# Graph network in four layers: joint set-up, the first dense part in pairs of groups, and one norm moved from DVE to ACT

## The chip, the cores and the metric

One core of a Trainium2 chip runs the whole program. The metric is the device time of one execution in microseconds (us). The engines are PE (TensorE, matmuls and transposes), DVE (VectorE), ACT (ScalarE), POOL (GpSimd, here the powers and the indirect DMAs) and SP (SyncE, which issues the ordinary DMAs). Each engine works through its own queue in the order in which the program was written, and waits on semaphores for the others.

## The reference

The input is a table `x` of 50000 nodes with 128 features, 12500 edges (`src`, `dst`, sorted by `dst`) and an edge feature table. Four layers follow one another, each on a normed copy of `x` and added to it (cut to what matters here):

```python
for layer in (L0, L1, L2, L3):
    h = jnp.maximum(_layernorm(x, axis=-1), 0.0)
    x = x + layer(h, edge_index, ...)

# L0: attention over the edges and a loop of each node to itself
xp = (h @ W).reshape(N, H, D)
alpha = leaky_relu(a_src[src] + a_dst[dst], 0.2)
e = exp(alpha - segment_max(alpha, dst)[dst]); w = e / (segment_sum(e, dst)[dst] + 1e-16)
z = segment_sum(xp[src] * w, dst) + bias
L0 = 0.5 * z + 0.7 * (z * sigmoid(z))
# L1: relu([h, segment_sum(edge_attr, dst)] @ W1 + b1) @ W2 + b2
# L2: leaky_relu(((h + segment_sum(h[src], dst)) / (1 + count)) @ W.T + b)
# L3: two attention convolutions (4 heads of 64, then 1 of 128) with leaky_relu
```

`_layernorm` is `(x - mean) / sqrt(var + 1e-5)` over the 128 features.

## The kernel before

**Two kinds of work.** A node that no edge ends at depends only on its own row. So a dense part computes all 50000 rows as if there were no edges, in 98 groups of 512 rows (a tile is 128 partitions x 4 rows x 128 features; `TG` is 4). A sparse part computes the rows at which edges end, in 25 units of 500 edges (126 partitions x 4 x 128), and stores its results past the end of the same tables. The program has a set-up, and then three passes between barriers. In the first, `dense_first` (tiles `da_...`: layers 0, 1 and 2 of all rows) runs beside a chain of three sparse flows: `project_ends` (`p_...`: gather the rows of both ends of an edge, norm and project them), `edge_softmax` (`q_...`) and `layers01` (`l_...`: layers 0 and 1 at the edges). Passes two and three are not touched.

**The order of the work.** A flow is written as stages of one group or unit per engine. `PLAN` gives for each flow a start, a period and an offset for each stage. `paced` yields the stages by their place in this planned time, `start + n * period + offset`, and `together` merges the flows of one engine by those places. The places are no clock: they fix only the order in each engine's queue, and semaphores do the rest. In the plan of before a group of the dense part comes every 11.08, a unit of `project_ends` every 22.15 from 99.6 on, the softmax from 723.84 on, a unit of `layers01` every 16.62 from 834.5 on.

**A group of the dense part**, with the lines of the profile: SP loads `da_x` (L460). For each of three layers DVE takes the moments in two instructions (`pair_stats`, L414), turns them into variance plus epsilon (`var`, L617: 4 values a partition), POOL raises it to -0.5 (`rstd`, L484, `ALU.pow` against a tile `half`), and then

- layers 0 and 2: DVE makes the shift -mean * rstd (`layer_shift`, L72), and ACT norms in four instructions of 128 x 128 with scale and bias (`norm_rows`, L78);
- layer 1: DVE norms by itself in four instructions (`layer_norm`, L66).

PE transposes (L565), ACT copies out of PSUM (L518), PE multiplies, and ACT and DVE finish the layer (L536, L639, L646; L541, L652; L546, L84, L662). Each layer has one PSUM tile, so that the transposes of layer 1 for the next group wait until L652 has read the last one.

**POOL's queue** in the first pass holds the three powers of each group, 200 gathers of `project_ends` (L1431, eight a unit), then the remap (`remap_some`): 100 indirect DMAs into the table `pos` (L489) and 100 out of it into `e_at` (L496), five per group from group 54 on (`"map": (54, 5)`), and the two powers of each unit of `layers01` (L1610).

**A unit of `layers01`**: DVE weights the two message tiles (L1734, L1738), PE sums over the edges of a node with selection matrices `e_sel` (L1680, L1681; L1693, L1695), where ACT carries one row from each sum to the next (L1625, L1637), ACT and DVE form layer 0's result (L1643, L1746, L1751), DVE takes its moments (L414, L1758), POOL the power `l_rsa`, DVE norms (`norm1`, L66 on `l_h`), PE transposes into `l_pu` (L1703), and so on to layer 1's result, whose norm (`norm2`) is by ACT.

**The set-up** is two blocks with a barrier between. `load_weights`: 20 weight loads by SP (L180), then DVE folds attention vectors into weights and splits the biases in three bf16 parts (L213 to L254), with constants by POOL. `load_edges`: four loads (L927 to L931), then some 50 instructions of DVE for masks and counts, helped by PE and POOL (L982 to L1030), then 25 times a PE spread and a DVE comparison that make `e_sel` (L969, L1033).

Of the kernel before, what the change touches and what calls it, by code (L numbers as in the profile page):

```python
# [107 lines left out]
def load_weights(nc, ctx, a):  # L108
# [30 lines left out]
    with ExitStack() as tmp:  # L139
        w2raw, b0, b1b, b4 = (tmp.enter_context(nc.sbuf_tensor(n, [P, D], F32)) for n in ("w2raw", "b0", "b1b", "b4"))  # L140
        att = [tmp.enter_context(nc.sbuf_tensor(f"att{k}", [P, n], F32))
               for k, n in enumerate((D, D, C3 * P, C3 * P, D, D))]
        prod = tmp.enter_context(nc.sbuf_tensor("prod", [P, 8, C3 * P], F32))
        w2t = tmp.enter_context(nc.psum_tensor("w2t", [P, D], F32))
        lpart = [tmp.enter_context(nc.sbuf_tensor(f"lpart{k}", [3, 1, D + 2], BF16)) for k in range(3)]
        lpartf = [tmp.enter_context(nc.sbuf_tensor(f"lpartf{k}", [3, 1, D + 2], F32)) for k in range(3)]
        lrest = tmp.enter_context(nc.sbuf_tensor("lrest", [3, 1, D + 2], F32))
        lsum = tmp.enter_context(nc.sbuf_tensor("lsum", [3, 1, D + 2], F32))
        part = [tmp.enter_context(nc.sbuf_tensor(f"part{k}", [3, 3, D], BF16)) for k in range(3)]
        partf = [tmp.enter_context(nc.sbuf_tensor(f"partf{k}", [3, 3, D], F32)) for k in range(3)]  # L150
        rest = tmp.enter_context(nc.sbuf_tensor("rest", [3, 3, D], F32))
        parts_sum = tmp.enter_context(nc.sbuf_tensor("parts_sum", [3, 3, D], F32))
        part_step = tmp.enter_context(nc.semaphore("part_step"))
        loaded = tmp.enter_context(nc.semaphore("weights_loaded"))
        ident_step = tmp.enter_context(nc.semaphore("ident_step"))
        prod_ready = tmp.enter_context(nc.semaphore("prod_ready"))
        w2_turned = tmp.enter_context(nc.semaphore("w2_turned"))
        block = tmp.enter_context(nc.Block())

        def rows(ap):  # L160
            return ap.rearrange("(a n) -> a n", a=1).to_broadcast([P, ap.shape[0]])

        loads = [
            (w.w0[:, 0:D], a["L0_gnn_W"]), (w.w1x[:, :], a["L1_gnn_W1"][0:D, :]),
            (w.w1e[:, :], a["L1_gnn_W1"][D:2 * D, :]), (w.w1b[:, :], a["L1_gnn_W2"]),
            (w2raw[:, :], a["L2_gnn_W"]), (w.w3[:, 0:C3 * P], a["L3_gnn_W1"]),
            (w.w4[:, :, 0:D], a["L3_gnn_W2"].rearrange("(c p) n -> p c n", p=P)),
            (b0[:, :], rows(a["L0_gnn_bias"])), (w.b1[:, :], a["L1_gnn_b1"].rearrange("(p a) -> p a", a=1)),
            (b1b[:, :], rows(a["L1_gnn_b2"])), (w.b2[:, :], rows(a["L2_gnn_b"])),
            (b4[:, :], rows(a["L3_gnn_bias2"])),  # L170
        ] + [(w.b3[:, c:c + 1], a["L3_gnn_bias1"][c * P:(c + 1) * P].rearrange("(p a) -> p a", a=1))
             for c in range(C3)] + [
            (t[:, :], rows(a[n].rearrange("h d -> (h d)"))) for t, n in zip(att, (
                "L0_gnn_att_src", "L0_gnn_att_dst", "L3_gnn_att_src1", "L3_gnn_att_dst1",
                "L3_gnn_att_src2", "L3_gnn_att_dst2"))]

        @block.sync
        def _(sp):
            for dst, src in loads:
                sp.dma_start(dst, src).then_inc(loaded, 16)  # L180

        @block.gpsimd
        def _(pool):
            pool.memset(w.half[:, :], -0.5)
            pool.memset(w.ones[:, :], 1.0)
            pool.memset(w.b4_parts[:, :], 0.0)
            pool.memset(w.bias_parts[:, :, :], 0.0)
# [2320 lines left out]
```

## Time and profile before

| | |
|---|---|
| median of 3 runs | 2523.3 us (2521.89 to 2524.61) |
| profiled execution | 2523.88 us, its span 2522.2 us |
| PE busy | 1899.1 us, 75% |
| DVE busy | 1873.4 us, 74% |
| ACT busy | 1550.9 us, 61% |
| POOL busy | 1569.4 us, 62% |
| set-up | 0 to 66 us |
| first pass | 66 to 1187 us |

Busy time counts the instructions of an engine, and not what its queue spends in issuing DMAs or in waiting. The first load of the dense part is issued at 65.57 us, that of the second pass at 1186.5 us, which gives the two bounds. POOL's first gather starts at 68.66 us.

### The profile page before, as it was taken

The numbers are of one execution on the slowest core, as the hardware profiler recorded it, in microseconds if no ns is written. First come the engines' busy times: TensorE is split into PE (matmuls) and PEld (weight loads), VectorE is DVE, ScalarE is ACT, GpSimd is POOL, SyncE is SP. The second block draws the span as 40 slices with busy tenths as digits, with TensorE's granted clock in tenths as the row PEclk, the third lists the DMA queues.
The fourth block names the chain that finished last, engine by engine and source line by source line (L and its number), as shares of the span: only waits on it lengthen the run. The fifth ranks groups of instructions, "written<-read, shape, count | busy, mean of one in ns | idle before, by whom it ended". The sixth has DMA issues, their size and how long they took to land. (4 is left out here: it accounts for less than half of the span.)

```text
span 2522.2 us, 42408 instructions
## 1 busy us (share of the span) xinstructions
PE 1899.1 (75%) x12041; PEld 1558.9 (62%) x12041; DVE 1873.4 (74%) x5168; ACT 1550.9 (61%) x3752; POOL 1569.4 (62%) x1292
## 2 busy tenths in 40 slices
PE   3488888887688888895999789996799999000675
PEld 2376776775566667684877578774488888000553
DVE  5599999999878878793899877769977776202543
ACT  0488888886667777684888777874466665000221
POOL 0888888858888888844888477731211110675587
PEclk9799999998799999997999999998899999555555
DMA  1244555544265455454677556652255544311353
GB/s 27 79 150 149 153 157 152 158 139 81 55 151 140 138 146 141 129 157 129 204 235 232 171 179 195 198 170 89 86 168 158 155 157 124 81 42 30 100 156 99
DMA packets 232922, 344.36 MB, mean 137 GB/s; under 512 B 68279, under 2 KB 86224, under 8 KB 232691
## 3 DMA queue, kind: packets, MB, share of 16 engines
q1 hardware_dynamic: 178291, 303.36, 39.2%
q0 software_dynamic: 54400, 38.30, 7.5%
q8 instruction: 99, 1.62, 0.3%
q14 instruction: 132, 1.08, 0.2%
HBM read 168.31 MB, written 173.55 MB: 136 GB/s over the span
## 5 line engine op out<-in xcount | busy, mean ns | idle before, releaser
L723 POOL TENSOR_TENSOR db_rs<-db_ve,half 128x4 f32<-128x4 f32 x98 | 131.2, 1339 | 424.1 <-DVE db_ve L790 423.0
L78 ACT ACTIVATE da_h<-da_x,da_nm,da_rs 128x128 f32<-128x128 f32 x784 | 322.1, 487 | 103.8 <-DVE da_nm L72 103.7
L484 POOL TENSOR_TENSOR da_rs<-da_ve,half 128x4 f32<-128x4 f32 x294 | 313.0, 1076 | 56.4 <-DVE da_ve L617 53.5
L565 PE MATMUL da_p<-ident,da_h 128*128 128x128 f32 x1176 | 175.5, 288 | 137.8 <-DVE da_x L652 109.6
L565 PEld LDWEIGHTS da_p<-ident,da_h 128*128 128x128 f32 x1176 | 139.3, 148 | 166.5 <-DVE da_h L66 115.9
L414 DVE BATCH_NORM_STATS2 da_st<-da_x 128x6 f32<-128x256 f32 x588 | 223.4, 421 | 8.7 <-DMA da_x<-in_x_dram 6.4
L770 PE MATMUL db_pa<-db_ht,w 128*128 128x512 f32 x392 | 203.2, 644 | 20.5 <-ACT db_ht L738 20.5
L99 PE MATMUL db_pa<-w,db_c1t 128*128 128x130 f32 x1568 | 209.7, 281 | 0.0
L99 PEld LDWEIGHTS db_pa<-w,db_c1t 128*128 128x128 f32 x1568 | 198.6, 197 | 9.2 <-issue 6.4
L518 ACT ACTIVATE da_ht<-da_p 128x512 f32<-128x512 f32 x294 | 169.2, 595 | 43.4 <-PE da_p L565 41.7
L78 ACT ACTIVATE db_h<-db_x,db_nm,db_rs 128x128 f32<-128x128 f32 x392 | 160.7, 484 | 36.1 <-DVE db_nm L72 36.0
L2298 POOL DMA_INDIRECT src<-t,e_at x100 | 120.9, 1209 | 95.8 <-POOLq L403 59.9
L2343 POOL DMA_INDIRECT out_dram<-l_out,e_row x100 | 130.0, 1300 | 73.4 <-issue 71.0
L1853 POOL DMA_INDIRECT l_hs<-t,e_at x100 | 155.6, 1556 | 28.6 <-issue 28.6
L496 POOL DMA_INDIRECT e_at<-pos,e_src x100 | 133.8, 1338 | 37.6 <-issue 37.6
L489 POOL DMA_INDIRECT pos<-e_place,e_row x100 | 127.9, 1279 | 36.1 <-issue 35.0
L1431 POOL DMA_INDIRECT p_xs<-in_x_dram,e_src x100 | 131.2, 1312 | 26.6 <-issue 26.0
L2016 POOL DMA_INDIRECT p_xs<-t,e_at x100 | 129.8, 1298 | 27.9 <-issue 27.6
L1431 POOL DMA_INDIRECT p_xd<-in_x_dram,e_dst x100 | 125.4, 1254 | 28.2 <-issue 27.5
L84 DVE SCALAR_TENSOR_TENSOR db_c1t<-db_c1z 128x1024 f32<-128x1024 f32 x98 | 120.0, 1225 | 23.8 <-ACT db_c1z L745 23.6
L591 PEld LDWEIGHTS da_p<-w2h,da_ht 128*128 128x128 f32 x784 | 115.3, 211 | 35.4 <-issue 31.3
L578 PE MATMUL da_p<-da_ht,w1x 128*128 128x512 f32 x196 | 127.5, 738 | 8.3 <-ACT da_ht L518 8.1
(337 smaller groups left out, 5792.5 us busy)
## 6 DMA issues: line engine op xcount, KB each, us to landing
t<-db_g SPq DMA_DIRECT2D x97, 260.0 KB
da_x<-in_x_dram SPq DMA_DIRECT2D x98, 256.0 KB, 3.3
db_x<-t SPq DMA_DIRECT2D x98, 256.0 KB
t<-da_h SPq DMA_DIRECT2D x97, 256.0 KB
t<-da_x SPq DMA_DIRECT2D x97, 256.0 KB, 3.8
out_dram<-db_out SPq DMA_DIRECT2D x97, 256.0 KB
l_x<-dst_rows SPq DMA_DIRECT2D x50, 224.0 KB
third<-p_vs SPq DMA_DIRECT2D x25, 448.0 KB
```

The source lines that it names most:

```text
L78: last = act.activation(out[:, j, :], x[:, j, :], ACT.Relu, bias=nm[:, j:j + 1], scale=rs[:, j:j + 1])
L99: last = pe.matmul(pa[:, j, 0:D + 2], ct[:, c, j, :], w.w4[:, c, :], start=False, stop=j % 2 == 1 and c == w.C3 - 1)
L414: last = dve.bn_stats(st[:, h, :], x[:, 2 * h:2 * h + 2, :].rearrange("p b n -> p n b"))
L484: pool.tensor_tensor(at(RS, u)[:, :], at(VE, u)[:, :], w.half[:, 0:TG], ALU.pow).then_inc(rstd_ready[k], 1)
L496: pool.indirect_dma_start(out=e.at[:, t:t + 1], out_offset=None, in_=e.pos, in_offset=bass.IndirectOffsetOnAxis(ap=e.src[:, t:t + 1], axis ...
L518: act.activation(at(HT[k], u)[:, :, :], PS[k][:, :, :], ACT.Relu if k == 1 else ACT.Copy)\
L565: last = pe.transpose(PS[k][:, j, :], at(H[k], u)[:, j, :], w.ident[:, :])
L723: pool.tensor_tensor(at(RS, u)[:, :], at(VE, u)[:, :], w.half[:, 0:TG], ALU.pow).then_inc(rstd_ready, 1)
L770: last = pe.matmul(pa[:, c, :], w.w3[:, c * P:(c + 1) * P], at(HT, u)[:, :, :].rearrange("p t n -> p (t n)"), start=True, stop=True)
L1431: pool.indirect_dma_start(out=at(tiles, u)[1:Q, j, :], out_offset=None, in_=x_dram, in_offset=bass.IndirectOffsetOnAxis(ap=rows[:, t:t + 1 ...
L1853: pool.indirect_dma_start(out=at(HS, u)[1:Q, j, :], out_offset=None, in_=t2, in_offset=bass.IndirectOffsetOnAxis(ap=e.at[:, t:t + 1], axis ...
L2343: pool.indirect_dma_start(out=out_dram, out_offset=bass.IndirectOffsetOnAxis(ap=e.row[:, t:t + 1], axis=0), in_=at(OUT, u)[1:Q, j, :], in_ ...
```

## The change

**Set-up.** `load_weights` and `load_edges` no longer open blocks of their own. Each keeps a program per engine, and `set_up` writes them into one block, the weights' between two parts of the edges'. The first part of the edges' goes up to the reciprocal of the counts on DVE (and to its transpose on PE), the second holds the selection matrices. `edge_buffers` (the first lines of the old `load_edges`) makes the edges' tiles beforehand. The one-column PSUM tile `cc` becomes a spare column of `w2t`.

**Pairs.** The dense part of the first pass is paced in 49 pairs of groups. Stages on whole tiles come twice in the plan, as `...a` and `...b`. Variance, power and shift come once a pair, on eight values a partition. Buffers: `x` and `x2` 4 to 5, `x1` 3 to 4, the small ones from 5 groups to 3 pairs. The remap comes ten to a pair from pair 27 on.

**Norm.** In `layers01` DVE's `norm1` becomes a shift `nm1`, and ACT norms in four instructions.

**Plan.** All figures of the flows of the first pass are new.

```diff
+def keep(programs, engine):
+    def kept(program):
+        programs[engine] = program
+    return kept
-def load_weights(nc, ctx, a):
+def load_weights(nc, ctx, tmp, a):
...
-        w2t = tmp.enter_context(nc.psum_tensor("w2t", [P, D], F32))
+    w2t = tmp.enter_context(nc.psum_tensor("w2t", [P, D + 1], F32))
...
 PLAN = {
-    "dense_first": (106.5, 11.08, {
-        "load": 0.00, "stats0": 1.53, "var0": 3.08, "rstd0": 16.10, "shift0": 20.08, "norm0": 22.05, ...
-        "y0": 31.88, "x1": 32.02, ... "x2": 51.09, ... "x3": 85.30, "keep2": 89.03, "keep3": 117.76, "map": 21.49,}),
-    "map": (54, 5),
-    "p0": (99.6, 22.15, {
-        "gs0": 0.00, "gs1": 7.05, "gs2": 10.13, "gs3": 16.01, "gd0": 7.61, "gd1": 14.24, "gd2": 15.27, ...
-    "q0": (723.84, 0.95, 3.0),
-    "l01": (834.5, 16.62, {
-        ... "x1": 26.48, "bn1": 29.71, "rstd1": 37.33, "norm1": 38.88, ... "tr": 39.54, ...
+    "dense_first": (106.0, 23.85, {
+        "loada": 0.00, "stats0a": 12.90, "loadb": 12.76, "stats0b": 16.48, "var0": 18.15, "rstd0": 26.37,
+        "shift0": 30.05, "norm0a": 35.44, ... "y0a": 47.20, ... "norm0b": 42.57, ... "y0b": 59.48, ...
+        "x2a": 79.33, ... "x2b": 91.73, ... "x3a": 125.86, ... "x3b": 128.29, ... "keep3b": 149.57, "map": 16.27,}),
+    "map": (27, 10),
+    "p0": (114.7, 23.85, {
+        "gs0": 12.72, "gs1": 47.60, "gs2": 49.68, "gs3": 53.93, "gd0": 0.00, "gd1": 8.03, "gd2": 9.67, "gd3": 31.71,
+    "q0": (804.38, 0.95, 3.0),
+    "l01": (922.5, 15.90, {
+        ... "x1": 29.22, "bn1": 31.31, "rstd1": 35.88, "norm1": 35.35, ... "tr": 40.56, ... "nm1": 37.36,}),
...
+def halves(stage, name):
+    return [(lambda v, b=b: stage(2 * v + b), name + "ab"[b]) for b in range(2)]
...
-    NS, NH, NT, NQ = 4, 3, 2, 5
+    NS, NT, NQ = 5, 2, 3
+    pairs = groups // 2
...
-                pool.tensor_tensor(at(RS, u)[:, :], at(VE, u)[:, :], w.half[:, 0:TG], ALU.pow).then_inc(rstd_ready[k], 1)
+                pool.tensor_tensor(at(RS, u)[:, :], at(VE, u)[:, :], w.half[:, :], ALU.pow).then_inc(rstd_ready[k], 1)
...
-                norm_rows(act, at(H[k], u), at(layer_in[k], u), at(RS, u), at(NM, u)).then_inc(h_ready[k], 1)
+                norm_rows(act, at(H[k], u), at(layer_in[k], u), at(RS, u // 2)[:, part], at(NM, u // 2)[:, part])\
+                    .then_inc(h_ready[k], 1)
...
-                dve.wait_ge(bn_ready[k], u + 1)
+                dve.wait_ge(bn_ready[k], 2 * (u + 1))
...
+def set_up(nc, weights, edges):
+    def between(engine, eng):
+        parts = edges[engine](eng)
+        next(parts)
+        weights[engine](eng)
+        next(parts, None)
...
+        def norm1(u):
+            act.wait_ge(nma_ready, u + 1)
+            past(act, turned, u)
+            norm_rows(act, H1[0], at(X1, u), at(RSA, u), at(NMA, u)).then_inc(h1_ready, 1)
...
-        def norm1(u):
+        def nm1(u):
             dve.wait_ge(rsa_ready, u + 1)
-            past(dve, turned, u)
-            layer_norm(dve, at(X1, u), moments(at(STA, u))[:, :, 1:2], at(RSA, u), H1[0], TG).then_inc(h1_ready, 1)
+            past(dve, h1_ready, u + 1 - 2)
+            layer_shift(dve, at(NMA, u), moments(at(STA, u))[:, :, 1], at(RSA, u)).then_inc(nma_ready, 1)
...
+        ph = Phase(nc, "mask")
+        e = edge_buffers(nc, ctx, a)
+        w = load_weights(nc, ctx, ph.ctx, a)
+        load_edges(nc, ph, e, w, a)
+        set_up(nc, w.programs, e.programs)
+        ph.end()
```

## Rows read from the trace of the kernel before

**Rows 1.** Busy time by stretch (instructions), granted clock, DMA share, GB/s.

```profile
core 0: us, PE busy (x) PEld busy (x) DVE busy (x) ACT busy (x) POOL busy (x), PEclk, DMA share, GB/s
66.00:100.00 34.00, 7.98 (x30) 6.01 (x30) 13.34 (x46) 9.42 (x19) 28.73 (x28) 0.52 0.29 79
100.00:540.00 440.00, 366.69 (x2574) 311.20 (x2575) 421.20 (x1404) 378.53 (x889) 379.56 (x323) 0.95 0.49 148
540.00:700.00 160.00, 119.49 (x710) 96.20 (x709) 144.77 (x399) 109.03 (x236) 122.50 (x105) 0.84 0.37 83
700.00:1078.00 378.00, 315.31 (x2106) 261.96 (x2106) 309.96 (x878) 272.77 (x698) 321.94 (x270) 0.95 0.54 142
1078.00:1187.00 109.00, 85.08 (x563) 68.87 (x562) 79.22 (x224) 74.29 (x193) 41.03 (x41) 0.89 0.44 136
```

**Rows 2.** Groups of POOL, 100 to 540 us: busy, mean ns, idle before.

```profile
L484 POOL TENSOR_TENSOR da_rs<-da_ve,half 128x4 f32<-128x4 f32 x141 | 145.1, 1041 | 10.8 <-DVE da_ve L617 8.9
L1431 POOL DMA_INDIRECT p_xs<-in_x_dram,e_src x90 | 118.8, 1320 | 23.8 <-issue 23.2 <-ACT da_h L78 0.6
L1431 POOL DMA_INDIRECT p_xd<-in_x_dram,e_dst x92 | 115.7, 1257 | 25.8 <-issue 25.1 <-ACT da_h L78 0.6
```

**Rows 3.** Groups of POOL, 700 to 1078 us.

```profile
L496 POOL DMA_INDIRECT e_at<-pos,e_src x100 | 133.8, 1338 | 37.6 <-issue 37.6
L484 POOL TENSOR_TENSOR da_rs<-da_ve,half 128x4 f32<-128x4 f32 x90 | 95.9, 1078 | 0.5
L489 POOL DMA_INDIRECT pos<-e_place,e_row x46 | 58.9, 1280 | 18.0 <-issue 17.7 <-ACT da_h L78 0.2
L1610 POOL TENSOR_TENSOR l_rsa<-l_vea,half 126x4 f32<-126x4 f32 x18 | 18.5, 1029 | 0.2
```

**Rows 4.** Waits of DVE, 700 to 1078 us: total, times, longest.

```profile
DVE da_nm L72 <- POOL da_rs L484: 49.1, 28, 6.3
```

**Rows 5.** Timeline of the set-up: start, duration, instruction, idle before.

```profile
16.31 1.97 DVE L213 TENSOR_TENSOR prod<-w,att 128x128 f32<-128x128 f32 x8 [16.31 <-DMA att<-in_L_gnn_att_dst_dram]
...
30.45 0.21 DVE L254 CAST b_parts<-parts_sum 3x128 bf16<-3x128 f32 x1
...
32.05 0.35 SPq L931 DMA_DIRECT2D mask_dx<-in_dst_dram  x1
...
34.55 0.23 DVE L986 CAST mask_df<-mask_dx 100x127 f32<-100x127 int32 x1 [3.35 <-DMA mask_dx<-in_dst_dram]
...
43.74 0.94 DVE L1030 RECIPROCAL mask_rc<-mask_cnt 100x125 f32<-100x125 f32 x1
...
46.05 0.68 DVE L1033 TENSOR_TENSOR e_sel<-mask_spread,mask_owner 126x504 f32<-126x504 f32 x1 [1.36 <-PE mask_spread L969]
...
64.60 0.25 DVE L1037 COPY e_rcount<-mask_rdown 126x100 f32<-126x100 f32 x1
```

**Rows 6.** Timeline of POOL: identity, first power.

```profile
2.08 0.28 POOL L191 TENSOR_SCALAR_AFFINE_SELECT ident<-ident 128x128 f32<-128x128 f32 x1 [0.24 <-POOL ident L189]
...
82.19 1.06 POOL L484 TENSOR_TENSOR da_rs<-da_ve,half 128x4 f32<-128x4 f32 x1
```

**Rows 7.** Timeline of DVE at 300 us.

```profile
300.79 0.18 DVE L617 TENSOR_SCALAR da_ve<-da_st 128x4 f32<-128x4 f32 x1
300.89 0.15 DVE L72 SCALAR_TENSOR_TENSOR da_nm<-da_st,da_rs 128x4 f32<-128x4 f32 x1
300.96 0.15 DVE L1516 SCALAR_TENSOR_TENSOR p_nm<-p_st,p_rs 126x4 f32<-126x4 f32 x1
```

**Rows 8.** Groups of POOL, 540 to 700 us.

```profile
L484 POOL TENSOR_TENSOR da_rs<-da_ve,half 128x4 f32<-128x4 f32 x44 | 50.5, 1159 | 19.2 <-DVE da_ve L617 18.8
```

**Rows 9.** Groups of DVE, 66 to 1187 us.

```profile
L66 DVE TENSOR_SCALAR l_h<-l_x,l_sta,l_rsa 126x128 f32<-126x128 f32 x100 | 29.3, 385 | 10.1 <-POOL l_rsa L1610 10.1
```

**Rows 10.** Groups of ACT, 700 to 1078 us.

```profile
L78 ACT ACTIVATE l_h<-l_x,l_nmb,l_rsb 126x128 f32<-126x128 f32 x64 | 26.2, 480 | 0.0
```

**Rows 11.** Waits of PE, 700 to 1078 us.

```profile
PE l_pu L1703 <- DVE l_h L66: 24.6, 16, 2.2
...
PE l_pz L1680 <- ACT l_ma L1625: 13.2, 8, 5.3
```

More of the change, by code:

```diff
@@ L467, in store @@
             return stage
-        yield from paced(groups, plan, [
-            (load, "load"), (store(t2_dram, H[2], h_ready[2], h2_stored), "keep2"),
-            (store(t3_dram, X3, x3_ready, x3_stored), "keep3")])
+        yield from paced(pairs, plan, halves(load, "load") + halves(store(t2_dram, H[2], h_ready[2], h2_stored), "keep2")
+                         + halves(store(t3_dram, X3, x3_ready, x3_stored), "keep3"))
         for stored in (h2_stored, x3_stored):
@@ L505, in remap_some @@
                     remap(t)
-        yield from paced(groups, plan, [(rstd(0), "rstd0"), (rstd(1), "rstd1"), (rstd(2), "rstd2"), (remap_some, "map")])
-        for t in range(max(0, maps * (groups - first_map)), 2 * e.tiles):
+        yield from paced(pairs, plan, [(rstd(0), "rstd0"), (rstd(1), "rstd1"), (rstd(2), "rstd2"), (remap_some, "map")])
+        for t in range(max(0, maps * (pairs - first_map)), 2 * e.tiles):
             remap(t)
@@ L546, in z2 @@
             act.activation(at(Z2, u)[:, :, :], PS[2][:, :, :], ACT.Copy).then_inc(z2_ready, 1)
-        yield from paced(groups, plan, [
+        yield from paced(pairs, plan, sum((halves(stage, name) for stage, name in (
             (norm(0), "norm0"), (turn(0), "turn0"), (s0, "s0"), (turn(1), "turn1"), (z1, "z1"),
-            (norm(2), "norm2"), (turn(2), "turn2"), (z2, "z2")])
+            (norm(2), "norm2"), (turn(2), "turn2"), (z2, "z2"))), []))
     @fl.on("tensor")
@@ L592, in mm2 @@
             last.then_inc(mm2_done, 1)
-        yield from paced(groups, plan, [
-            (turn(0), "tr0"), (mm0, "mm0"), (turn(1), "tr1"), (mm1, "mm1"), (mm1b, "mm1b"), (turn(2), "tr2"), (mm2, "mm2")])
+        yield from paced(pairs, plan, sum((halves(stage, name) for stage, name in (
+            (turn(0), "tr0"), (mm0, "mm0"), (turn(1), "tr1"), (mm1, "mm1"), (mm1b, "mm1b"), (turn(2), "tr2"),
+            (mm2, "mm2"))), []))
     @fl.on("vector")
@@ L926, in _ @@
         def _(sp):
[L927 to L933 removed]
+            between("sync", sp)
@@ L962, in _ @@
[L962 to L971 removed]
+            between("tensor", pe)
@@ L1038, in load_edges @@
-    ph.end()
-    return e
+            between("vector", dve)
 class Weights:
@@ L1785, in _ @@
         ready(dve)
[L1786 removed]
+        yield from paced(units, plan, [(ma, "ma"), (mb, "mb"), (y0, "y0"), (x1, "x1"), (bn1, "bn1"), (nm1, "nm1"),
                                        (x2, "x2"), (bn2, "bn2"), (nm2, "nm2")])
```

494 lines of the change are left out of this document (257 added, 237 removed), and 25 rows, old and new, of the table PLAN.

## The prediction

> **What bounds the kernel now.** I read the busy time of every engine stretch by stretch first, because the page's averages (DVE 74%, PE 75%, POOL 62%, ACT 61%) mix stages with different limits. The change touches only the set-up (0 to 66 us) and the first pass (66 to 1187); what follows is untouched, so 2522.2 - 1187 = 1335 us are carried over. In [rows 1] the reader is to see four stages of the first pass. From 100 to 540 us (dense part beside the projection of the edge ends) DVE is busy 421 of 440 us. From 540 to 700 (softmax) it is busy 145 of 160. From 700 to 1078 (edge layers 0 and 1 with the remap) DVE falls to 310 of 378, PE is at 315, POOL at 322. From 1078 to 1187 the pass drains.
>
> Then I read POOL's groups with their idle time, because "busy" leaves out what a queue spends between its DMAs. From 100 to 540 [rows 2]: gathers 118.8 + 115.7 busy and 48.3 of "issue", or 282.8 / 182 = 1.55 us a gather, and 145.1 for 141 powers: 429 of 440 us. So POOL is as full as DVE. From 700 to 1078 [rows 3]: remap DMAs 133.8 + 58.9 + 55.3 of issue = 248 for 146 (1.70 each), powers of the dense part 95.9 for 90, of edge layer 0 18.5 for 18, and of edge layer 1 nearly as much again. That is some 380 by the rows, which overlap a little, in 378 us: POOL never waits, and is the bound of this stage. The waits say the same from the other side: DVE waits 49.1 us for a dense power [rows 4].
>
> **The set-up.** The two blocks become one: SP issues the four edge loads ahead of the weight loads, DVE does the edge masks up to the reciprocal, then the weights, then the selection matrices. From [rows 5]: DVE's first weight instruction waits for DMAs until 16.31, its weight work ends at 30.45 + 0.21 = 30.66 (14.35 us long), the last needed edge load is issued at 32.05 and its data is used at 34.55 (2.5 us later), the masks end at 43.74 + 0.94 = 44.68 (10.1 us), and selection with the last copy runs from 46.05 to 64.85 (18.8 us). In the changed kernel the edge loads are issued by about 2 us, land at 4.5 (by the 2.5 us) to 8.5 (by the 6 us that weights need), and the masks are done at 15 to 19. The weights' own arrival moves by four more issues, at about 0.4 us: 17.7. So the masks lie in the wait for the weights. Weights from about 18 to 32.4, selection 18.8 more: 51.2, against 64.85. I take -13 (bounds -14 and -9.5). Nothing is added: PE's transposes run ahead in the same order, POOL's two triangle selections now follow the identity, and the store of the node numbers moves behind 20 weight loads but is needed only by the remap, hundreds of us later.
>
> **Start of the pass.** Before, POOL works through nine gathers (from 68.7 on, 1.5 us each) ahead of the first power at 82.19 [rows 6], and DVE is busy for only 13.3 of the 34 us to 100 [rows 1]. By the new plan four gathers come ahead of the first power (26.37 into a pair, against gathers at 8.7, 16.7, 18.4 and 21.4): some 5 x 1.5 = 7.5 us earlier, less 0.8 as the first power is wider and waits for two groups. The queue's work is only reordered and POOL is soon full, so I count -4 (0 to -7).
>
> **Pairs.** Per pair the dense part issues 3 powers, 3 variances and 2 shifts of eight values a row where it had 6, 6 and 4 of four. On DVE the variance shows 0.18 us and the shift 0.15 [rows 7], but neighbours overlap: the next instruction starts 0.10 and 0.07 later. With the variances around it, which are not all so well covered, I take 0.13 and 0.07: a pair saves 3 x 0.13 + 2 x 0.07 = 0.53 us (by the full durations 0.84; if eight cost twice as much, 0). On POOL all hangs on the power of 8: the trace has only 4 (1.04 us in [rows 2], 1.08 in [rows 3]). Bounds: one price whatever the width, 1.04; twice, 2.08. The nearest row for the fixed part is the identity's triangle selection, 128 columns in 0.28 us [rows 6]: a POOL instruction with far more columns costs little, so of the 1.04 probably no more than 0.28 is fixed and the rest goes with the columns. That gives 1.80 and up; I take 1.85, near that end, and a pair saves 6 x 1.05 - 3 x 1.85 = 0.75 us of POOL.
>
> The Trainium skill, GPSIMD Engine Reference, section 2.1, speaks against the pairs: this engine runs an ordinary software loop over the elements, and the dispatch that a second instruction pays is tens of cycles. By it the eight would cost nearly 2.08, POOL would gain next to nothing, and the time would be that of rival 2.
>
> Stage by stage:
> - 100 to 540: 141 powers are 47 groups [rows 2], 18.7 us a pair. DVE needs 0.53 less, POOL 12.4 + 5.55 = 18.0 instead of 18.7, so 18.2: 23.5 pairs x 0.5 = -12 (0 to -15).
> - 540 to 700: 44 powers [rows 8] are 15 groups, and DVE's chain of the softmax sets the pace: 7.5 x 0.53 = -4 (0 to -7).
> - 700 to 1078: POOL. 90 powers become 45 of 1.85: 95.9 - 83.3 = -12.6. With the power at 2.08 it is -2, at 1.04 -49, but PE (315 busy) would fill such a stage as DVE fills the first one (421 of 440, 96%) at 329 us, with DVE and ACT close behind; I end at -43. I take -13.
> - Drain: by the plan's own figures, 6 groups and 7 units of the edge layers were left when the remap's last DMA was due, now 9 and 8. Each group is about 6.8 us of DVE (421 / 47 = 9.0, of which some 2.2 are half a unit of the projection), so 15 to 20 us more work lies here, while the same groups no longer lie in the bound stage, whose remap starts about 1.7 groups earlier in the dense part's progress (16 us). I count +2 (+12 to -10).
>
> **The norm by ACT.** Per unit DVE loses four instructions of 385 ns (1.25 us, as they overlap) [rows 9] and gains a shift at 0.07; ACT gains four of about 0.41 (26.2 us / 64, [rows 10]), 1.65 a unit. In the stage where these run POOL is the bound, so DVE's 19 x 1.2 = 23 us go into its idle time, worth 0 there; ACT goes from 273 to 304 busy of some 365 us, still under PE. In the drain DVE's relief of 8 x 1.2 counts about half: -4. Queued behind the norm on ACT are the carries of the sums' first row, for which PE already waits 13.2 us [rows 11]; one norm ahead of a carry holds the next sum by up to 1.65. That costs +1 to +3; I take +2. If POOL were not the bound, this cover would be gone and the moved norm would save up to 23 us less ACT's stalls.
>
> **Sum.** -13 - 4 - 12 - 4 - 13 + 2 - 4 + 2 = -46 against the profiled execution's 2523.9 us (span 2522.2 and 1.7 around it; the median of the runs is 2523.3, the same within 0.6). An order written anew rarely reaches every bound at once: with 2 to 3 us of friction for the rest, 2480.
>
> **Rivals.**
> 1. The power's cost is mostly fixed (1.0 to 1.4 us for eight). For it: nothing else in the trace has this function, and four columns at 0.25 us each would be slow. Against: the triangle selection's 0.28. POOL then drops to some 340 us in the remap stage and PE and DVE take over: 25 to 30 us more than forecast, 2450 to 2457.
> 2. The power doubles, all of it going with the columns, so that POOL stays the bound at its old rate: only the set-up, the start, part of the DVE gain and the drain are left: -13 - 4 - 3 - 4 - 2 = -26, and with the same friction 2500.
> 3. Slower than before: the edge layers' chain becomes the bound. The new plan runs a unit per 1.33 groups instead of 1.5, starts it some 2.8 groups later, and puts 1.65 us of norm on ACT between the power and the transpose of the single H1, while PE already waits 24.6 us for that norm [rows 11]. A stall of 0.9 us in each of 25 units eats half of the gain; it decides from 46 / 25 = 1.85 us a unit. At 2.5 us a unit the time is 2523.9 - 46 + 62 = 2540. For it: the chain power, shift, four norms, transpose, turn has three engines instead of two. Against: units take 18 to 20 us each now, far over that chain.
> 4. The change does nothing measurable: set-up gained, and lost again by the plan's later start of the edge layers (2.8 groups x 4.5 us): 2523.
>
> **Chances.** Forecast (2465 to 2492) 0.50; rival 1 0.17; rival 2 (2492 to 2512) 0.19; rival 3 0.09; rival 4 0.05. The measurement of this kernel can tell about 0.2% (5 us) from no change. Faster 0.86, same 0.05, slower 0.09. The range takes in rivals 1 and 2 to their middles and leaves out 3 and 4: 2450 to 2508. The forecast's own range is 2465 to 2492.
>
> **What would show it.** Set-up: the first load of the dense part at about 52 us instead of 65.6. Power of eight: its mean in the lines, 147 of them, 1.85 (1.04 and 2.08 are the rivals). First stage: a pair in 18.2 us, 48 or 49 groups in 440 us. Remap stage: POOL without waits still, DVE busy less, its wait for the powers about the same. ACT: 200 norms in the edge layers, busy 304. Drain: the last store of the first pass near 1141 us. I would be wrong by the power's price above all, then by the new order: waits of PE for the norm of over 60 us, or of ACT for the shift, would be rival 3.

## The result and the profile after

| | before | changed |
|---|---|---|
| median | 2522.6 us (4 runs, 2519.9 to 2524.6) | 2499.3 us (4 runs, 2497.1 to 2501.0) |
| span of the profiled execution | 2522.2 us | 2496.3 us |
| ratio, 95% interval | | 0.9908 (0.9891 to 0.9925) |

The change makes the kernel 23 us faster, half of the 44 that were forecast. 2499 lies outside the forecast's own range of 2465 to 2492. It lies in the wide range of 2450 to 2508, which took in half of rival 2's, and next to rival 2's 2500, but not by rival 2's mechanism, as the rows show. All ratios are of executions in the fast state, so that one execution of experiment 6, which took 3065 us beside 2539 to 2546 of the other three, is left out of its ratio.

Busy time of the changed kernel by stretch, with bounds that mark the same events as in [rows 1]:

```profile
100.00:535.00 435.00, 372.66 (x2523) 310.81 (x2524) 398.48 (x1271) 373.94 (x874) 346.73 (x247) 0.95 0.49 149
535.00:700.00 165.00, 118.69 (x712) 93.27 (x710) 137.47 (x348) 111.04 (x241) 134.35 (x102) 0.87 0.49 83
700.00:1026.00 326.00, 276.07 (x1866) 231.88 (x1866) 251.16 (x663) 262.04 (x684) 261.26 (x195) 0.94 0.54 148
1026.00:1161.00 135.00, 111.71 (x778) 92.73 (x776) 98.64 (x259) 113.51 (x297) 49.89 (x42) 0.95 0.44 140
```

The first load of the second pass, which was issued at 1186.5 us, is now issued at 1161.0. The rest of the program takes 1335 us in both (1332 to 1341 in the other kernels, whose later passes are the same). So all of the 25.5 us between the two profiles lies in the set-up and the first pass. Against [rows 1] both engines that were full in the first stage have time over now: DVE is busy 398 of 435 us (92%, where it had 96%), and POOL 347. Something else must set the pace there (experiment 5). PE's granted clock is 0.95 there, as before. And the drain is longer: 135 us.

The set-up, in the timeline of the changed kernel (start, duration, instruction, idle time before it):

```profile
3.63 0.23 DVE L1022 CAST mask_df<-mask_dx 100x127 f32<-100x127 int32 x1 [2.55 <-DMA mask_dx<-in_dst_dram]
```

```profile
16.39 1.97 DVE L219 TENSOR_TENSOR prod<-w,att 128x128 f32<-128x128 f32 x8 [2.63 <-DMA att<-in_L_gnn_att_dst_dram]
...
30.68 1.25 DVE L1070 TENSOR_TENSOR e_sel<-mask_spread,mask_owner 126x504 f32<-126x504 f32 x2
...
49.81 0.25 DVE L1074 COPY e_rcount<-mask_rdown 126x100 f32<-126x100 f32 x1
50.78 18.49 SPq L478 DMA_DIRECT2D da_x<-in_x_dram  x6
...
59.82 1.69 POOL L501 TENSOR_TENSOR da_rs<-da_ve,half 128x8 f32<-128x8 f32 x1
```

The masks' first instruction starts at 3.63 us, the weights' first at 16.39, almost where it stood in [rows 5], so the masks lie in the wait for the weights. Selection starts at 30.68 and ends at 50.06. The first load is issued at 50.78 instead of 65.57 us: -14.8. The first power, 16.6 us after the first load in [rows 6], starts 9.0 us after it. The projection's first norm of gathered rows moved the other way: it started 30.1 us after the first load and now starts 36.2 us after it (first start in the lines of experiment 5, less 65.6 and 50.8).

POOL from 100 to 535 us, to be held against [rows 2]:

```profile
L1493 POOL DMA_INDIRECT p_xs<-in_x_dram,e_src x91 | 122.3, 1344 | 23.2 <-issue 22.3
L501 POOL TENSOR_TENSOR da_rs<-da_ve,half 128x8 f32<-128x8 f32 x71 | 118.7, 1684 | 24.0 <-DVE da_ve L641 22.1
L1493 POOL DMA_INDIRECT p_xd<-in_x_dram,e_dst x85 | 106.8, 1256 | 41.2 <-DVE p_hd L66 21.7 <-issue 19.5
```

The power of eight columns takes 1.684 us. The gathers' groups have a second releaser now: 21.7 us of waits for DVE's norm of the gathered rows, and the powers wait 22.1 us for the variance. POOL was full here and no longer is. From 700 to 1026 us, against [rows 3], it still is:

```profile
L513 POOL DMA_INDIRECT e_at<-pos,e_src x100 | 131.1, 1311 | 37.0 <-issue 37.0
L501 POOL TENSOR_TENSOR da_rs<-da_ve,half 128x8 f32<-128x8 f32 x36 | 60.8, 1709 | 0.1
L506 POOL DMA_INDIRECT pos<-e_place,e_row x27 | 35.3, 1307 | 14.0 <-issue 14.0
L1672 POOL TENSOR_TENSOR l_rsa<-l_vea,half 126x4 f32<-126x4 f32 x17 | 19.6, 1154 | 13.6 <-DVE l_vea L1825 13.6
```

Busy and issue time and the 15.3 us of the other edge power leave only 13.6 us of waits in 326. DVE waits on POOL as before [rows 4], now mostly in fewer and longer pieces:

```profile
DVE da_h L66 <- POOL da_rs L501: 33.8, 6, 9.1
```

The moved norm on ACT in the same stretch (answering to [rows 10]), and what PE waits for (to [rows 11]):

```profile
L78 ACT ACTIVATE l_h<-l_x,l_nma,l_rsa 126x128 f32<-126x128 f32 x68 | 27.9, 479 | 17.8 <-DVE l_nma L72 17.8
```

```profile
PE l_pc L1760 <- ACT l_ea L1699: 13.4, 6, 4.4
```

The norm costs 27.9 us for 68 instructions, 0.41 each, as forecast; ACT stands 17.8 us before it. PE no longer waits for it at all (it waited 24.6 us for DVE's), since the new plan leaves more place between them. The waits for the carries are 13.4 us for `l_ea` and 1.2 us for `l_ma`, in a stage 52 us shorter than that of [rows 11], where `l_ma` alone had 13.2.

**Four pieces.** The issue times of the remap's DMAs cut the pass well. In the lines of a tile the columns are shortest/median/longest in ns, then first and last start in us. The kernel before, and the changed one:

```profile
L489 POOL DMA_INDIRECT pos<-e_place,e_row x100: 1185/1195/2272, 574.3 to 810.1; - x100
L496 POOL DMA_INDIRECT e_at<-pos,e_src x100: 1205/1210/2268, 817.2 to 1074.2; - x100
```

```profile
L506 POOL DMA_INDIRECT pos<-e_place,e_row x100: 1185/1195/2341, 535.9 to 762.1; - x100
L513 POOL DMA_INDIRECT e_at<-pos,e_src x100: 1205/1212/1683, 770.8 to 1025.1; - x100
```

| piece | before | changed | difference | forecast |
|---|---|---|---|---|
| set-up (to the first load) | 65.6 | 50.8 | -14.8 | -13 |
| first load to first remap DMA | 508.7 | 485.1 | -23.6 | -32 |
| first to last remap DMA | 499.9 | 489.2 | -10.7 | -17 |
| last remap DMA to the second pass | 112.3 | 135.9 | +23.6 | +16 |
| sum | 1186.5 | 1161.0 | -25.5 | -46 |

The forecast's terms are sorted by these pieces: the second is -4, -12 and the 16 us by which the remap starts earlier in the dense part's progress; the third -13 and -4; the fourth +2 without those 16, and the norm's -4 and +2. Three of the four pieces fall short, by 8, 6 and 8 us. But the second and fourth pieces also move with the place at which the remap starts. The progress of the dense part tells the gain apart from that place. Layer 0's `y0` on DVE, counted up to 634 us behind the first load, before and changed (the number in brackets):

```profile
65.57:700.00 634.43, 43.74 (x64) 0.90 0.45 128
```

```profile
50.78:685.00 634.22, 43.53 (x64) 0.90 0.48 128
```

It is 64 in both. Up to there, that is to the end of the softmax, the dense part has gained nothing from its start, its pairs or its plan, where -20 was forecast. So the 10.7 us that the first pass gained are gained behind it, with the remap, the edge layers and the drain, for which the same terms of the forecast come to -13. The edge flows are not in this count.

### The profile page after: what moved, and what is told of

It is laid out like the page before. It is cut to its first block and busy times, and to the rows that moved or that the text cites. A ratio compares the mean times of both kernels' runs of the same rounds, so it can differ in the third digit from the quotient of the medians.

```text
span 2496.3 us, 41672 instructions
## 1 busy us (share of the span) xinstructions
PE 1903.8 (76%) x12041; PEld 1557.0 (62%) x12041; DVE 1815.8 (73%) x4848; ACT 1587.7 (64%) x3852; POOL 1509.4 (60%) x1145
## 3 DMA queue, kind: packets, MB, share of 16 engines
q8 instruction: 99, 1.62, 0.3%
## 5 line engine op out<-in xcount | busy, mean ns | idle before, releaser
L501 POOL TENSOR_TENSOR da_rs<-da_ve,half 128x8 f32<-128x8 f32 x147 | 246.7, 1692 | 50.1 <-DVE da_ve L641 47.6
L584 PE MATMUL da_p<-ident,da_h 128*128 128x128 f32 x1176 | 191.7, 295 | 111.2 <-DVE da_h L66 54.3
L78 ACT ACTIVATE db_h<-db_x,db_nm,db_rs 128x128 f32<-128x128 f32 x392 | 160.7, 483 | 36.2 <-DVE db_nm L72 36.1
L1493 POOL DMA_INDIRECT p_xd<-in_x_dram,e_dst x100 | 125.2, 1252 | 45.6 <-issue 23.6
L66 DVE TENSOR_SCALAR da_h<-da_x,da_st,da_rs 128x128 f32<-128x128 f32 x392 | 111.1, 358 | 49.3 <-POOL da_rs L501 49.2
L89 PE MATMUL da_p<-bias_parts,ones 128*128 128x512 bf16 x294 | 118.2, 402 | 20.3 <-ACT da_z1t L560 8.8
```

What stands on the lines that cost most here:

```text
L78: last = act.activation(out[:, j, :], x[:, j, :], ACT.Relu, bias=nm[:, j:j + 1], scale=rs[:, j:j + 1])
L501: pool.tensor_tensor(at(RS, u)[:, :], at(VE, u)[:, :], w.half[:, :], ALU.pow).then_inc(rstd_ready[k], 1)
L584: last = pe.transpose(PS[k][:, j, :], at(H[k], u)[:, j, :], w.ident[:, :])
L1493: pool.indirect_dma_start(out=at(tiles, u)[1:Q, j, :], out_offset=None, in_=x_dram, in_offset=bass.IndirectOffsetOnAxis(ap=rows[:, t:t + 1 ...
```

## The experiments

Each but experiment 8 is timed beside the kernel before on the same chip. Ratios are to the kernel before, whose median was 2525.6, 2522.0 and 2521.3 us in the three sets. Where two experiments are compared, their ratios are divided.

**1. The joint set-up alone.** The functions of the set-up from the changed kernel, everything else (`PLAN`, `dense_first`, `layers01`) from before.

```diff
-    "dense_first": (106.0, 23.85, {
+    "dense_first": (106.5, 11.08, {
...
```

> The kernel before with the joint set-up alone (plan, groups and norms as before). Theory A (the set-up gives its whole gain, the first pass of the changed kernel gives the other 8 us): the first load of the dense part at 50.8 us instead of 65.6, the rest unchanged, 2523 - 15 = 2508. Rival B (part of the set-up's gain is lost at once, because POOL's gathers, not the start, set the first stage): 2515 to 2520.

Measured: 2510.1 us, ratio 0.9948 (0.9931 to 0.9965), so -13.1 us by the ratio. Theory A, within the interval of 9 to 17 us. Over half of the gain is here, and what is left for pairs, plan and norm together is 0.9908 / 0.9948 = 0.9960, -10 us.

**2. The norm by ACT alone**, in the kernel before.

```diff
-        "x1": 26.48, "bn1": 29.71, "rstd1": 37.33, "norm1": 38.88, ...
+        "x1": 26.48, "bn1": 29.71, "rstd1": 37.33, "nm1": 38.88, "norm1": 39.00, ...
```

> The kernel before with the norm of edge layer 0's result on ACT alone (shift at the old place of the norm, norm just behind it). Theory A (POOL is the bound where this runs, so DVE's 25 us are worth nothing and ACT has room): 2519 to 2525. Rival B (ACT's four instructions hold the carries and PE): 2530 to 2540. Rival C (DVE's relief counts): 2505 to 2515.

Measured: 2529.6 us, ratio 1.0019 (1.0006 to 1.0032), +5 us. It lies just between theories A and B: DVE's 25 us are worth nothing there, and ACT's four instructions cost a little.

**3. Four buffers for the gathered rows.** My first explanation of the first stage: POOL waits for the norm of the gathered rows because a ring of three buffers closes too early.

```diff
-    XS, XD, HS, HD = (... (("xs", 3), ("xd", 3), ("hs", 2), ("hd", 2)))
+    XS, XD, HS, HD = (... (("xs", 4), ("xd", 4), ("hs", 2), ("hd", 2)))
-                    past(pool, used, u + 1 - 3)
+                    past(pool, used, u + 1 - 4)
```

> The changed kernel with four instead of three buffers for the gathered rows of either side. Theory A (the new plan spreads the eight gathers of a unit over 54 of its 23.85-long pairs' time, so that the ring of three buffers closes a loop through gathers, moments, norm and the next gather, which sets 18.75 us a pair in the first stage): POOL's 21.7 us of waits for the norm of the gathered rows vanish, a pair takes 18.2 us, total 2499 - 12 = 2487. Rival B (another loop, or the sum of the waits in the new order, sets the pace): POOL's waits move to other names and the total stays within 3 us of 2499.

Measured: 2499.5 us, ratio 0.9896 (0.9864 to 0.9929): no gain that can be told from the changed kernel's 0.9908. The theory fell. The projection still takes 18.8 us a pair. Its waits of POOL and of PE, 100 to 535 us (total, times, longest):

```profile
POOL da_rs L501 <- DVE da_ve L641: 41.0, 37, 7.3
```

```profile
PE p_pt L1536 <- ACT p_hs L78: 41.0, 23, 1.8
```

POOL's 21.7 us for the norm have gone over to the powers (22.1 before, 41.0 now). The 41.0 us that PE waits for ACT's norm of the gathered rows is the same to the digit as in the changed kernel. A wait that stays when others wander is a candidate.

**4. The norm back on DVE, in the changed kernel.**

```diff
-            norm_rows(act, H1[0], at(X1, u), at(RSA, u), at(NMA, u)).then_inc(h1_ready, 1)
+            layer_norm(dve, at(X1, u), moments(at(STA, u))[:, :, 1:2], at(RSA, u), H1[0], TG).then_inc(h1_ready, 1)
```

> The changed kernel with the norm of edge layer 0's result back on DVE, at the place of the shift. Theory A (ACT, busy 46 to 49 of 50 us from 1000 to 1100 us, is what lengthens the drain, so the moved norm costs there): 2487 to 2493. Rival B (the moved norm gains some 2 us, as forecast, or DVE's relief carries the drain): 2500 to 2512.

Measured: 2502.4 us, ratio 0.9925 (0.9898 to 0.9952). Theory A is out: ACT's norm doesn't cost in the new plan. If it gains, then less than this can tell (4 us between the ratios, whose intervals overlap).

**5. The transposes of the gathered rows later in PE's order.** The wait that stayed, once a pair: 41.0 us in 23 pieces, in the changed kernel too. Here are two pairs in PE's timeline of the changed kernel, and the same two in ACT's:

```profile
282.05 0.65 PE L1536 MATMUL p_pt<-ident,p_hs 126*128 126x126 f32 x4 [1.78 <-ACT p_hs L78]
...
284.08 1.02 PE L597 MATMUL da_p<-da_ht,w1x 128*128 128x512 f32 x2
...
297.13 1.09 PE L584 MATMUL da_p<-ident,da_h 128*128 128x128 f32 x8
300.00 0.95 PE L1536 MATMUL p_pt<-ident,p_hs 126*128 126x126 f32 x4 [1.78 <-ACT p_hs L78]
...
302.01 1.82 PE L610 MATMUL da_p<-w2h,da_ht 128*128 128x128 f32 x8
303.67 1.02 PE L597 MATMUL da_p<-da_ht,w1x 128*128 128x512 f32 x2
```

```profile
280.36 1.64 ACT L78 ACTIVATE p_hs<-p_xs,p_nm,p_rs 126x128 f32<-126x128 f32 x4
...
285.14 0.69 ACT L560 ACTIVATE da_z1t<-da_p,b 128x512 f32<-128x512 f32 x1 [0.57 <-PE da_p L597]
...
298.31 1.63 ACT L78 ACTIVATE p_hs<-p_xs,p_nm,p_rs 126x128 f32<-126x128 f32 x4
...
304.73 0.69 ACT L560 ACTIVATE da_z1t<-da_p,b 128x512 f32<-128x512 f32 x1 [2.22 <-PE da_p L597]
...
317.91 1.63 ACT L78 ACTIVATE p_hs<-p_xs,p_nm,p_rs 126x128 f32<-126x128 f32 x4
```

In each pair PE stands for 1.78 us until ACT has finished its norm `p_hs`, does the transposes of the gathered rows (L1536) and layer 2's matmuls (L610), and only then the matmul of layer 1 (L597) that feeds ACT's next instruction (L560). From there to the end of the next `p_hs` ACT waits for only some 1.1 us in all. In the first of the two pairs the loop takes 3.1 us on PE (282.0 to 285.1) and 14.8 on ACT (285.1 to 299.9), 17.95 from one `p_hs` to the next (280.36 to 298.31). In the second the 14.8 us on ACT are the same, but PE's share is 4.7 us (300.0 to 304.7), and the pair takes 19.60. The same instructions of PE cost more there, L1536 0.95 us instead of 0.65. The busy time of these stretches shows why, in the column behind POOL's:

```profile
282.00:285.10 3.10, 3.05 (x21) 2.48 (x22) 2.97 (x10) 2.56 (x7) 2.49 (x3) 1.00 0.98 284
285.10:298.20 13.10, 12.23 (x91) 10.23 (x90) 12.40 (x44) 11.97 (x27) 11.58 (x9) 1.00 0.47 144
300.00:303.70 3.70, 3.70 (x18) 3.55 (x19) 3.63 (x14) 2.51 (x7) 3.06 (x4) 0.54 0.95 305
```

Behind the second of the two waits the granted clock is 0.54 for 3.7 us, that is 1.2 GHz for nearly all of it, where it is 1.00 (2.4 GHz) in the pair before. From the third pair on the two lengths alternate through the stage, 17.95 and 19.60 us, mean 18.78, in this kernel and in that of experiment 3 alike. In the kernel before, where POOL is full, the starts of `p_hs` lie 17.6 to 19.8 us apart with no such alternation. So the orders of PE and ACT close a loop that neither DVE nor POOL can shorten. At 17.95 us it would be quick enough, and the clock that falls in every second pair behind PE's wait adds 1.65 us to it. The experiment puts the transposes of the gathered rows behind that matmul (`tr` 2.3 later in the plan):

```diff
-        "stats": 53.99, "roots": 56.06, "norm_dst": 67.04, "norm": 66.64, "tr": 70.88, "turn": 88.77,
+        "stats": 53.99, "roots": 56.06, "norm_dst": 67.04, "norm": 66.64, "tr": 73.20, "turn": 88.77,
```

> The changed kernel with one figure of the plan changed: the transpose of the gathered rows on PE 2.3 later, so that PE does the second group's first matmul of layer 1 ahead of it. Theory A (in each pair PE stands before that transpose until ACT's norm of the gathered rows is done, 41 us over 23 pairs, then does 4.9 us of work before the matmul for which ACT waits 2.2 us: a loop between the orders of PE and ACT sets 18.75 us a pair): that wait of PE falls under 10 us, a pair takes 17.9 to 18.3, total 2499 - 10 to 18 = 2481 to 2489. Rival B (the pace is set elsewhere): within 3 us of 2499.

Measured: 2486.3 us, ratio 0.9852 (0.9836 to 0.9869), 14 us less than the changed kernel's 0.9908. The norm of the gathered rows on DVE (100 instructions, 25 units) gives the length of a pair, first to last start less 1.0 us over 24. Before, changed, and here:

```profile
L66 DVE TENSOR_SCALAR p_hd<-p_xd,p_st,p_rs x100: 331/336/734, 95.7 to 544.2; 126x128 f32<-126x128 f32 x100
```

```profile
L66 DVE TENSOR_SCALAR p_hd<-p_xd,p_st,p_rs x100: 327/335/773, 87.0 to 538.1; 126x128 f32<-126x128 f32 x100
```

```profile
L66 DVE TENSOR_SCALAR p_hd<-p_xd,p_st,p_rs x100: 327/345/746, 87.7 to 524.7; 126x128 f32<-126x128 f32 x100
```

That is 18.65, 18.75 and 18.17 us a pair. PE's wait for `p_hs` is gone. The one that is now its largest is in pieces of at most 1.3 us:

```profile
PE da_p L597 <- ACT da_ht L535: 30.8, 24, 1.3
```

The granted clock is 1.00 from 150 to 500 us, where the changed kernel has 0.95:

```profile
150.00:500.00 350.00, 298.40 (x2110) 245.28 (x2111) 329.30 (x1058) 313.61 (x733) 294.65 (x210) 1.00 0.53 160
```

Theory A, and the 18.2 us a pair that the prediction had for this stage. With the wait went the falls of the clock. They were worth 0.82 us a pair on the mean (18.78 - 17.95), which is more than the 0.6 that was gained: without them this loop would even be a little shorter than what bounds in experiment 5. The edit took both away at once, so that the clock's part and the loop's part have not been measured apart.

**6. Powers of four again.** Only the merging of the powers is undone; variance, shift, plan and all else stay.

```diff
-                pool.tensor_tensor(at(RS, u)[:, :], at(VE, u)[:, :], w.half[:, :], ALU.pow).then_inc(rstd_ready[k], 1)
+                pool.tensor_tensor(at(RS, u)[:, 0:TG], at(VE, u)[:, 0:TG], w.half[:, 0:TG], ALU.pow)
+                pool.tensor_tensor(at(RS, u)[:, TG:2 * TG], at(VE, u)[:, TG:2 * TG], w.half[:, 0:TG], ALU.pow)\
+                    .then_inc(rstd_ready[k], 1)
```

> The changed kernel with each power of eight columns done as two of four on POOL (1.69 us becomes about 2.08, 147 times). Theory A (POOL is still the bound while the remap runs, and not in the first stage, where the loop of PE and ACT is): the first stage unchanged, the remap's stretch longer by 20 pairs x 3 x 0.39 = 23 us, total 2515 to 2524. Rival B (the width of the power is worth nothing, since POOL no longer bounds any stage): within 3 us of 2499. It also tells what the merging of powers, by itself, gave.

Measured: ratio 1.0079 (1.0054 to 1.0103), 43 us more than the changed kernel, nearly twice what theory A had. The first stage is not unchanged: the norm of the gathered rows

```profile
L66 DVE TENSOR_SCALAR p_hd<-p_xd,p_st,p_rs x100: 328/336/749, 87.0 to 556.4; 126x128 f32<-126x128 f32 x100
```

gives 19.5 us a pair, and DVE now waits for the gathers, 41.5 us from 100 to 535:

```profile
DVE p_st L426 <- DMA p_xs<-in_x_dram,e_src: 41.5, 20, 4.0
```

So the first pass has its limits close together. With 0.39 us a power more, eight gathers at 1.62 us and six powers at 1.03 us (means of this run in that stage) are 19.1 us of POOL a pair, above the 18.78 of the loop: POOL is the nearest bound of the first stage again. The first pass grew by 36 us (second pass from 1196.7 instead of 1161.0), of 57 that POOL had more to do. The other 6 us of the profile lie behind it, in code that is the same; they are about the spread of that part over all kernels here (1332 to 1341 us).

**7. Nine remap DMAs a pair instead of ten.**

```diff
-    "map": (27, 10),
+    "map": (27, 9),
```

> The changed kernel with nine remap DMAs to a pair instead of ten, so that the remap ends two pairs later, where POOL has nothing else to do. Theory A (POOL is the bound from pair 27 to 47 and idle in the drain, 50 of 135 us busy): each of the 20 pairs is up to 1.7 us shorter, the drain starts later by two pairs, total 2499 - 10 to 20. Rival B (PE and ACT, 85% and 80% busy there, are as near to their limit in this order): within 4 us of 2499.

Measured: 2471.7 us, ratio 0.9793 (0.9776 to 0.9810), 29 us less than the changed kernel, more than theory A's 20. The remap's DMAs:

```profile
L506 POOL DMA_INDIRECT pos<-e_place,e_row x100: 1186/1202/2342, 536.9 to 783.8; - x100
L513 POOL DMA_INDIRECT e_at<-pos,e_src x100: 1205/1213/1666, 787.0 to 1110.8; - x100
```

From the first to the last they take 573.9 us instead of 489.2, and the drain behind them 24.6 instead of 135.9, so the two together are 26.6 us shorter. That the pairs got shorter shows in one and the same power, the 116th of the dense part, in the changed kernel and here:

```profile
869.06 1.68 POOL L501 TENSOR_TENSOR da_rs<-da_ve,half 128x8 f32<-128x8 f32 x1
```

```profile
846.89 1.68 POOL L501 TENSOR_TENSOR da_rs<-da_ve,half 128x8 f32<-128x8 f32 x1
```

It comes 22 us earlier. POOL had been the bound for most of 489 us and was then busy for 51 of 136, with no remap left to do.

**8. The power by itself.** A kernel that leaves out the whole computation, with powers and products at several widths. It was timed once. Columns: busy, mean ns of one.

> A kernel that leaves out the whole computation and copies the input to the output; before that POOL does 20 powers each at 1, 2, 4, 8, 16 and 32 columns, and 20 products each at 4 and 32, every one after the last has landed. Theory A (a fixed part and a part per column, through the 1.02 to 1.04 us of four and the 1.69 of eight: 0.37 fixed and 0.165 a column): 0.53, 0.70, 1.03, 1.69, 3.0, 5.6 us. Rival B (steps of a block of columns): 1, 2 and 4 columns cost the same. The product at 4 columns gives the fixed part of an instruction with two inputs: 0.2 to 0.4 us.

```profile
L2574 POOL TENSOR_TENSOR rs<-ve,half 128x32 f32<-128x32 f32 x20 | 108.5, 5426 | 1.6
...
L2574 POOL TENSOR_TENSOR rs<-ve,half 128x8 f32<-128x8 f32 x20 | 32.7, 1636 | 1.6
...
L2574 POOL TENSOR_TENSOR rs<-ve,half 128x1 f32<-128x1 f32 x20 | 11.0, 550 | 3.7 <-DVE ve L2563 2.2
```

```profile
L2574 POOL TENSOR_TENSOR rs<-ve,half 128x4 f32<-128x4 f32 x17 | 17.1, 1007 | 1.3
```

```profile
L2574 POOL TENSOR_TENSOR rs<-ve,half 128x32 f32<-128x32 f32 x20 | 5.0, 252 | 1.6
```

0.55, 0.70, 1.01, 1.64, 2.90 and 5.43 us for 1, 2, 4, 8, 16 and 32 columns: a fixed 0.39 and 0.157 a column, and the product 0.20 and 0.25 us for 4 and 32. Theory A to a few per cent.

**9. Both edits of the plan together** (5 and 7).

```diff
-        ... "norm": 66.64, "tr": 70.88, ...     "map": (27, 10),
+        ... "norm": 66.64, "tr": 73.20, ...     "map": (27, 9),
```

> The changed kernel with both edits of the plan together: the transpose of the gathered rows 2.3 later, and nine remap DMAs to a pair. Theory A (the two act in different stages, the first before 540 us, the second after): 2499 - 13 - 28 = 2458, within 4. Rival B (what one gives the other takes, as the remap's stretch is then reached sooner but no faster): 2465 to 2472.

Measured: 2457.3 us, ratio 0.9748 (0.9732 to 0.9764). Theory A: the two add. This version beats both kernels, by 64 us the one before and by 40 (0.9748 / 0.9908 = 0.9839, 1.6%) the changed one.

**10. The same with four buffers for the gathered rows** (edit of 3).

```diff
-    XS, XD, HS, HD = (... (("xs", 3), ("xd", 3), ...
+    XS, XD, HS, HD = (... (("xs", 4), ("xd", 4), ...
```

> The same with four buffers for the gathered rows of either side. Theory A (with the loop of PE and ACT gone, POOL's 12.8 us of waits for the norm of the gathered rows and DVE's 13.3 us for the gathers are the next bound in the first stage): 5 to 10 us faster than with three buffers. Rival B (DVE, 94% busy, is): within 3 us of it.

Measured: 2457.2 us, ratio 0.9746 (0.9730 to 0.9763). No gain beyond noise, as rival B had it: the ring of three is not the limit, here or in experiment 3. That DVE is the limit instead, which rival B also says, is not shown by this.

**11. The same as 9 with the norm back on DVE** (edit of 4).

```diff
-            norm_rows(act, H1[0], ...)
+            layer_norm(dve, at(X1, u), ...)
```

> The same (three buffers) with the norm of edge layer 0's result back on DVE. Theory A (once POOL is no longer the bound where the edge layers run, DVE's relief of 25 us counts, and the moved norm is worth something): 5 to 12 us slower than with the norm on ACT. Rival B (ACT and PE are the limit there): up to 8 us faster.

Measured: 2461.8 us, ratio 0.9769 (0.9751 to 0.9788), 5 us above experiment 9, with intervals that overlap: the lower edge of theory A. Experiment 4 leans the same way, by 4 us. If the moved norm is worth anything in the new plan it is some 4 to 5 us; neither run is clear of noise.

**12. Four remap DMAs a group in the kernel before**, from group 49 on.

```diff
-    "map": (54, 5),
+    "map": (49, 4),
```

> The kernel before with four remap DMAs to a group from group 49 on instead of five from 54 on. Theory A (also before the change POOL is the bound while the remap runs and idle in the drain, so the pace of the remap is worth the same there as in the changed kernel): 2523 - 10 to 25. Rival B (five groups of the first stage, where POOL is full with gathers, now carry four remap DMAs each, and that costs what the rest gives): within 5 us of 2523 or slower.

Measured: 2492.6 us, ratio 0.9876 (0.9855 to 0.9898), -31 us, above theory A's range.

```profile
L489 POOL DMA_INDIRECT pos<-e_place,e_row x100: 1186/1194/2277, 537.1 to 799.6; - x100
L496 POOL DMA_INDIRECT e_at<-pos,e_src x100: 1208/1212/2188, 807.6 to 1117.8; - x100
```

The remap runs over 580.7 us instead of 499.9, the drain is 35 instead of 112. The two together are 3 us longer, but the remap starts 37 us earlier, beside the last gathers, where it cost the projection only 2.8 us (last norm of gathered rows at 547.0 instead of 544.2). Two figures in the old plan give at least as much as the whole change: 31 us beside 23, with intervals that just touch.

## Why the prediction came out as it did

- **Set-up, right in its mechanism.** -13 forecast, -13.1 measured alone (experiment 1) and -14.8 by the first load, a little beyond the bound of -14. The masks lie under the weights' wait, as forecast. The weights start at 16.4 and not at 18, since the four issues ahead of them did not delay their arrival, and the end is at 50.06 (51.2).
- **The start, -4 forecast.** The first power comes 7.6 us earlier within the pass (forecast 7.5 less 0.8), but the projection's first norm comes 6 us later, since five gathers now stand behind that power. No gain of it is left at 634 us behind the first load.
- **The first stage, -12 forecast and nothing gained (18.65 to 18.75 us a pair).** This is the step that failed most. "DVE needs 0.53 less, POOL 12.4 + 5.55 = 18.0 instead of 18.7, so 18.2": both engines did need less, POOL even less than forecast, and both then had time over (DVE 92% busy). But the new plan's order on PE and ACT closes a loop with a wait of 1.78 us of PE in it, and behind every second such wait the clock falls, so that a pair takes 17.95 or 19.60 us in turn. Experiment 5 opens the loop, the clock stays at 1.00, and a pair takes 18.17; how much of that is the loop's and how much the clock's stays open. I had read the plan's figures for POOL's queue and not put PE's and ACT's in order, and had made nothing of the granted clock of 0.95 in [rows 1]. Whether the old order pays for its 0.95 in the same way was not tried.
- **The softmax stage, -4 forecast.** 15 groups' `y0` in 160 us before, 15 in 165 now: nothing was gained. In the new plan POOL is full there (11 us of waits in 165, by its groups), with the remap that now starts at its beginning. No run tries that by itself.
- **The power's price, 1.85 forecast, 1.69 measured.** The fixed part is 0.39 us, more than the 0.28 that I took from the triangle selection. The Trainium skill, GPSIMD Engine Reference, section 2.1, has a loop over the elements: experiment 8 agrees in the part that grows with the columns (0.157 us each). The page's tens of cycles are for one call inside the engine. The prediction took them for all that a second instruction pays, and by experiment 8 a second power pays 0.39 us, so that the pair saves 0.39 of 2.02. Most of it seems to be the power's own: a product of four columns takes 0.20 us in all.
- **The remap's stretch.** POOL is the bound there, before and after, as forecast; experiments 6, 7 and 12 agree. From the first to the last remap DMA -17 was forecast, with the softmax stage's -4 in it, and -10.7 measured, though the power was cheaper than assumed: POOL's queue has waits it had not before, 13.6 us for the edge layers' variance (0.2 in [rows 3]). That they make up the difference is read from the rows and not tried.
- **The drain, +16 forecast by its piece, +23.6 measured.** I counted 15 to 20 us of additional work there, and the direction was right. What I did not see is how much of the drain hangs on the remap's pace: "POOL never waits, and is the bound of this stage" stands in the prediction, [rows 1] has POOL busy for 41 of the 109 us behind it, and the two together say that the remap's pace was the thing to change. It is worth 29 us after the change (experiment 7) and 31 before it (experiment 12).
- **The norm by ACT.** Forecast +2 and -4, so -2: alone in the old plan +5 (experiment 2), in the new one perhaps -4 (experiments 4 and 11, neither clear of noise). The cover was named rightly: in experiment 2 DVE's relief is worth nothing while POOL bounds.
- **The rivals.** Rival 2 gives 2500, but for another reason: its POOL at the old rate is contradicted by the power (0.39 us saved, not 0) and by experiment 6, where undoing the merging costs 43 us. Its sum takes -4 for the start and -3 from DVE, neither of which came, so that its 2500 is met by luck. Rival 3 (the edge layers' chain) does not show: PE waits nowhere for that norm. "An order written anew rarely reaches every bound at once" with its 2 to 3 us was the term that should have carried what the order cost, and it was set far too small. Without the merged powers the new plan, pairs and norm stand at 1.0079 / 0.9948 = 1.013, 33 us slower than the old ones: in this plan, which was written for merged powers, the merging is worth 43 us, and the first pass's edit without it costs 33.

## What to carry to other kernels

When a change comes with a new static order, put the instructions of every engine in that order and look for a loop between two queues; sums of busy time say what a stage could take, not what the order lets it take. An engine that is full in one stage and idle in the next is a reason to spread its movable work over both, before any of it is made cheaper. Among the waits of a trace, the one that keeps its size when a buffer is added elsewhere may be part of the loop, which an edit of the order can then test. And a wait of PE is to be priced with the granted clock of the stretch behind it, which here cost 1.65 us in every second pair beside a wait of 1.78.

## What the runs showed of the hardware

- POOL's power: 0.39 us fixed and 0.157 us a column of 128 partitions (0.55 us for 1, 5.43 for 32), beside 0.20 us for a product of 4 columns and 0.25 for one of 32.
- A wait of PE of 1.78 us between stretches where it is nearly full (12.2 of 13.1 us busy): in every second pair the granted clock was 0.54 in the 3.7 us behind it, and the same work took 4.7 us instead of 3.1. With the wait gone the clock was 1.00 from 150 to 500 us. Why every second one, no run tells.
- An indirect DMA of the first pass holds POOL for 1.25 to 1.34 us on the mean, and the queue for about 0.30 more, so that the 400 of the changed kernel take some 640 us of the 1110 of its first pass.
